# Where the maxima are padded and when the last two chunks are read back, in a five-layer attention kernel

### Which function is being tuned?

```python
def _attn(x, wq, wk, wv, wo, bq, bk, bv, bo):          # causal: layers f0, f1, g0, g1
    q = (x @ wq + bq).reshape(Bb, T, H, hd).transpose(0, 2, 1, 3)   # T=2048, H=16, hd=8
    k = (x @ wk + bk).reshape(Bb, T, H, hd).transpose(0, 2, 1, 3)
    v = (x @ wv + bv).reshape(Bb, T, H, hd).transpose(0, 2, 1, 3)
    att = jnp.einsum('bhqd,bhkd->bhqk', q, k) * hd ** (-0.5)
    att = jnp.where(jnp.tril(jnp.ones((T, T), bool)), att, -jnp.inf)
    att = jax.nn.softmax(att, axis=-1)
    y = jnp.einsum('bhqk,bhkd->bhqd', att, v).transpose(0, 2, 1, 3).reshape(Bb, T, C)
    return y @ wo + bo

def _L0_attn_b_ref(x, Wq, bq, Wk, bk, Wv, bv, Wp):     # full: layer b, no mask
    ...
    scores = jnp.einsum('bnhi,bmhi->bnhm', q, k) / math.sqrt(D)
    out = jnp.einsum('bnhm,bmhe->bnhe', jax.nn.softmax(scores, axis=-1), v)
```

### Which lines change?

GpSimd pads the maxima in the projection, ahead of its stack loads, under a group of semaphores of their own. In the projection SyncE and GpSimd read back only the chunks up to 1. In causal layers SyncE sends its read of chunk 2 after the first of its moves (shifts and writes of results) and that of chunk 3 after the second; GpSimd sends its half of chunk 2 ahead of the first block that it hides, and of chunk 3 ahead of the fifth. In the full layer both send these reads at the start of their attention part.

```diff
-def project_qkv(nc, m, n, first=None, layer=None):
+EARLY = 2
+
+def project_qkv(nc, m, n, buffers, first=None, layer=None):
...
         def _(pool):
...
-            for c in range(1, CHUNKS):
-                load_stacks(pool, c, 1)
+            buffers.pad(nc, m)
+            load_stacks(pool, 1, 1)
 
         @block.sync
         def _(sp):
...
-                    if c and part == 0:
+                    if part == 0 and 0 < c <= EARLY:
                         load_stacks(sp, c - 1, 0)
-            load_stacks(sp, CHUNKS - 1, 0)
...
+    def pad(self, nc, m):
+        padded = m.phase_semaphores("pads")("h_padded")
+        for x in self.layouts:
+            nc.gpsimd.memset(self.maxima[x][:, :, :, :], MASKED).then_inc(padded, 1)
...
-        padded = sem("h_padded")
+        padded = m.named["h_padded"]
...
         @block.gpsimd
         def _(pool):
-            for x in layouts:
-                nc.gpsimd.memset(maxima[x][:, :, :, :], MASKED).then_inc(padded, 1)
             if load_experts:
                 weights = ExpertWeights(nc, m, pool, raw_weights)
+            if not causal:
+                for c in range(EARLY, CHUNKS):
+                    projected["load"](pool, c, 1)
             for k, u in enumerate(on_diagonal):
+                if k % 4 == 0 and k // 4 < CHUNKS - EARLY:
+                    projected["load"](pool, EARLY + k // 4, 1)
...
-            for kind, g in plan.moves:
+            if not causal:
+                for c in range(EARLY, CHUNKS):
+                    projected["load"](sp, c, 0)
+            for k, (kind, g) in enumerate(plan.moves):
                 (shift if kind == "shift" else write)(g)
+                if causal and k < CHUNKS - EARLY:
+                    projected["load"](sp, EARLY + k, 0)
```

More of the change, by code:

```diff
@@ L785, in project_qkv @@
     return {"h": (h_ready, CHUNKS), "high": (high_ready, 2 * CHUNKS), "rest": (rest_ready, 2 * CHUNKS),
-            "v": (v_kept, CHUNKS)}
+            "v": (v_kept, CHUNKS), "load": load_stacks}
 SCAN_KEYS = 512
@@ L1319, in _ @@
                 pool.wait_ge(added, CHUNKS)
-                m.clear(pool, "project", "attention")
+                m.clear(pool, "project", "pads", "attention")
         @block.sync
@@ L1499, in _ @@
                 if y == CLEAR_AT:
-                    m.clear(pool, "project", "attention", "finish")
+                    m.clear(pool, "project", "pads", "attention", "finish")
                 if e == 0 and c >= 2:
@@ L1847, in layer @@
         buffers = AttentionBuffers(nc, ctx, n, not mixing, load_experts)
-        projected = project_qkv(nc, m, n, first=first, layer=number)
+        projected = project_qkv(nc, m, n, buffers, first=first, layer=number)
         attention_heads(nc, m, n, buffers, projected)
```

### What did one profiled run look like?

One profiled execution on the slowest core, in us unless ns is written; L12 is line 12 of the kernel. 1 busy time (PEld: TensorE's weight loads), 2 busy tenths in 40 slices (PEclk: granted clock), 3 DMA queues, 4 the chain that ended last, 5 costly groups with the idle time before them and its releaser, 6 DMA issues. The chain is left out here.

```text
span 3309.4 us, 71725 instructions
## 1 busy us (share of the span) xinstructions
PE 2676.8 (81%) x28144; PEld 1186.6 (36%) x28144; DVE 2563.4 (77%) x3323; ACT 2275.7 (69%) x4368; POOL 568.4 (17%) x1096
## 2 busy tenths in 40 slices
PE   3459999699499994749999999289996996699976
PEld 3322332487233332512222222233332784223325
DVE  5659998477499993769999996489994675699956
ACT  1137898377278984439999999158885674488965
POOL 3033110244131101000000000132101442221001
PEclk8669999699599996869999999689998898799988
DMA  1060000221500001130000000510001213300010
GB/s 31 5 146 27 13 10 10 60 59 42 127 21 14 12 10 45 50 80 8 10 8 8 10 8 10 136 37 15 12 10 41 61 49 78 77 16 12 10 36 26
DMA packets 105438, 119.05 MB, mean 36 GB/s; under 512 B 15063, under 2 KB 83213, under 8 KB 105101
## 3 DMA queue, kind: packets, MB, share of 16 engines
q1 hardware_dynamic: 96460, 96.63, 10.4%
q0 software_dynamic: 4480, 13.90, 2.0%
q10 hardware_dynamic: 4160, 3.93, 0.6%
HBM read 70.31 MB, written 43.78 MB: 34 GB/s over the span
## 5 line engine op out<-in xcount | busy, mean ns | idle before, releaser
L1201 ACT ACTIVATE h_probsf<-h_ps_scoresf 128x512 f32<-128x512 f32 (+3 forms) x1216 | 603.6, 552 | 182.3 <-PE h_ps_scoresf L1151 169.9
L1201 ACT ACTIVATE h_probsg<-h_ps_scoresg 128x512 f32<-128x512 f32 (+3 forms) x1216 | 603.5, 552 | 174.5 <-PE h_ps_scoresg L1151 162.0
L1201 ACT ACTIVATE h_probsb<-h_ps_scoresb 128x512 f32<-128x512 f32 x1024 | 556.3, 596 | 94.3 <-PE h_ps_scoresb L1151 84.3
L1173 PE MATMUL h_ps_valuesf<-h_probsf,v_all 128*9 128x256 f32 (+2 forms) x4608 | 352.1, 378 | 29.1 <-POOL h_probsf L1264 22.3
L1173 PE MATMUL h_ps_valuesg<-h_probsg,v_all 128*9 128x256 f32 (+2 forms) x4608 | 348.1, 374 | 26.0 <-POOL h_probsg L1264 18.6
L1173 PE MATMUL h_ps_valuesb<-h_probsb,v_all 128*9 128x256 f32 x4096 | 318.0, 382 | 9.4 <-ACT h_drainedb L1208 4.9
L1225 DVE TENSOR_REDUCE h_maxima_0b<-h_ps_scanb 128x2 f32<-128x1024 f32 x256 | 292.4, 1216 | 30.9 <-POOL h_maxima_2b L1256 21.5
L1225 DVE TENSOR_REDUCE h_maxima_2b<-h_ps_scanb 128x2 f32<-128x1024 f32 x256 | 292.8, 1216 | 6.7 <-PE h_ps_scanb L1113 6.7
L1113 PE MATMUL h_ps_scanf<-k_stack,q_stack 48*128 48x512 bf16 (+3 forms) x1280 | 218.4, 364 | 74.7 <-DVE h_maxima_0f L1232 47.1
L1225 DVE TENSOR_REDUCE h_maxima_0f<-h_ps_scanf 128x2 f32<-128x1024 f32 x224 | 259.3, 1219 | 23.0 <-PE h_ps_scanf L1113 22.8
L1113 PE MATMUL h_ps_scang<-k_stack,q_stack 48*128 48x512 bf16 (+3 forms) x1280 | 217.2, 361 | 73.8 <-DVE h_maxima_0g L1232 47.3
(11 more groups left out here) (406 smaller groups left out, 4324.3 us busy)
## 6 DMA issues: line engine op xcount, KB each, us to landing
q_stack<-combine_weights SPq DMA_DIRECT2D x64, 256.0 KB, 3.2
q_stack<-in_L_ffn_e_w SPq DMA_DIRECT2D x24, 256.0 KB, 2.8
q_stack<-q_parts SPq DMA_DIRECT2D x20, 256.0 KB, 4.0
k_stack<-k_parts SPq DMA_DIRECT2D x20, 256.0 KB, 8.2
attended<-h_drainedf SPq DMA_DIRECT2D x16, 256.0 KB, 2.2
attended<-h_drainedf SPq DMA_DIRECT2D x32, 128.0 KB, 1.9
attended<-h_drainedb SPq DMA_DIRECT2D x32, 128.0 KB, 1.9
attended<-h_drainedg SPq DMA_DIRECT2D x16, 256.0 KB, 2.2
```

The costliest lines, as they stand in the source:

```text
L1173: last = nc.tensor.matmul(ps_values[32 * j:32 * j + VD, low:high], m.v_all[:, kb, QUAD * quad + j, :], probs[:, (u + j % banks) % RING_P, ...
L1201: nc.scalar.activation(by_head(probs[:, of % RING_P, :], of), by_head(ps_scores[:, of % RING_S, :], of), ACT.Exp, scale=SOFTMAX_SCALE).the ...
```

### How long did it take before?

| | |
|---|---|
| time, median of 3 runs | 3318.35 us (3314.36 to 3318.41) |
| the profiled execution's own time | 3311.18 us |
| its span | 3309.4 us |
| TensorE matmul busy | 2676.8 us (81%) |
| VectorE busy | 2563.4 us (77%) |
| ScalarE busy | 2275.7 us (69%) |
| GpSimd busy | 568.4 us (17%) |
| DMA queue of SyncE | 96.63 MB, 10.4% of 16 engines |

### Faster or slower?

Faster: a run takes 2.2% less time than it did.

The changed kernel takes 3240.39 us (median of 4 runs, 3238.16 to 3244.43), against 3316.36 us (median of 4 runs, 3308.88 to 3318.41) for the kernel before: a ratio of 0.9776, 95% interval 0.9757 to 0.9795. That is 76.0 us off by the medians, and 71.6 us by the spans of the two profiled executions (3309.4 and 3237.8 us). No engine's work has changed: TensorE is busy for 2675.3 us (2676.8 before), ScalarE for 2275.1 us (2275.7), VectorE for 2564.1 us (2563.4). What has shrunk is idle time. In the page's groups of instructions, the exponentials of the causal layers show it; the columns at the end are busy time, mean ns, and idle time of ScalarE ahead of them with what ended most of it.

The account below looks back on a forecast made before the run. The prediction took the kernel to lose time in idle openings of five attention stages, where VectorE waits for late pads. 60 us from four causal layers and 3 from the full layer: 3318.35 - 63 = 3255 us, range 3235 to 3285.

Parts of the forecast that it names:

- the main cause: Opening of each attention stage: VectorE waits for pads behind GpSimd's last stack load, about 21.9 us per causal layer, 21.5 full.
- the step on the full layer: Full layer: its fourth scan needs chunk 3, so only three scans move ahead, gaining some 3 us.
- The wait that was misread: GpSimd's stack loads: the pads are late because GpSimd sits 28.2 us on the write of chunk 3.
- the pads' wait would not come back in full: Causal layers: of 21.9 us only 15 return, as group 0's shift lies in SyncE's queue behind the writes of chunk 3.
- The term that was too small: SyncE's queue, causal layers: one 768 KB load less ahead of the writes of chunk 3 saves 3.7 us at 206 GB/s.
- The term that was missed: Causal layers: shift lands with the writes' end; moved loads of chunks 2, 3 cost GpSimd some 2 us each, mostly hidden.
- its 890 less 3.7 us: Second causal layer: writes of chunk 3 end near 890 us before; 3.7 us less puts the shift near 889.
- its 15 us: Causal layer opening: first exponential moves from after 905 us to near 891, 15 us a layer, 60 for four.
- The way to slower: Second and third shifts queue behind moved loads, stopping scores about 12 us twice per causal layer: 3350 us; slower 0.03.
- the 63 forecast: Whole kernel: gain of 63 us, from 60 in four causal layers and some 3 in the full layer.

### Why was the prediction right on the whole, and where its steps missed?

The prediction was 3255 us (3235 to 3285), faster with 0.94; measured were 3240.39 us. The direction and the main cause were right; two steps inside the sum were wrong in opposite ways, the step on the full layer was wrong, and one wait was misread.

**The main cause.** Each causal layer opened with about 22 us in which VectorE and ScalarE stood still and TensorE hardly worked (0.01, 0.00 and 1.51 us in the second causal layer), because the first scores waited for reads of chunks 2 and 3 that group 0 doesn't use. They did so through two gates in a row: VectorE waited for pads that GpSimd wrote behind its loads of those chunks, and the shift (the row of negated maxima that the first scores read) stood behind SyncE's loads of the same chunks. The second gate was hidden by the first: in the kernel before, SyncE's loads had all but landed when the shift was ready. Taking both loads out of the way brought the first exponential of a causal layer from 64.2 to 47.5 us after the layer's first transpose, four times 16.7 us, 66.7 of the 71.6 us between the two profiled executions. With the pads early and every load in its old place the kernel took 3298.63 us (0.9953 of the time before); with SyncE's loads of chunks 2 and 3 moved behind its first two moves, and GpSimd's loads and pads as before, 3275.05 us (0.9880); with the whole change 3240.39 us (0.9776): neither gate is worth its full gain without the other. With the pads put back behind GpSimd's load of chunk 1 the changed kernel took 3239.01 us, so the pads' place ahead of all loads is not itself the cause; what held them was GpSimd's waits for the writes of chunks 2 and 3.

**The wait that was misread.** The prediction put GpSimd's wait of 28.2 us down to the write of chunk 3. GpSimd waits for three writes in turn, and in the timeline of the second causal layer before, these are its loads of chunks 1, 2 and 3:

```profile
868.11 1.23 POOL L635 DMA_DIRECT2D q_stack<-q_parts  x2 [28.23 <-DMA q_parts<-p_partsf]
879.41 1.11 POOL L635 DMA_DIRECT2D q_stack<-q_parts  x2 [8.97 <-DMA q_parts<-p_partsf]
891.04 1.11 POOL L635 DMA_DIRECT2D q_stack<-q_parts  x2 [9.42 <-DMA q_parts<-p_partsf]
```

The 28.2 us belong to chunk 1, and after the change they are still there (27.7 us). What kept the pads were the two waits behind it, 9.0 and 9.4 us with the loads they belong to. The sum did not use the 28.2 us, so the slip cost it nothing.

**That the pads' wait would not come back in full** was foreseen, and why: of the 21.9 us that VectorE waited in a causal layer the prediction counted 15, since the shift lies in SyncE's queue behind the writes of chunk 3. Measured were 16.7. With the pads alone early, TensorE waited 17.1 us for that shift in the second causal layer. The Trainium skill, "DMA: Bandwidth & Descriptors", section "Queues, rings and completion order", says that each DMA engine consumes a queue's descriptors in ring order; the traces fit that: sent right behind both of SyncE's loads, the shift took 8.5 us (mean) from being sent to the first exponential, and 4.5 us in the kernel before, where they had all but landed. With the pads alone early it took 9.6 us, but there GpSimd's load of chunk 3 was under way as well.

**The term that was too small: when the writes of chunk 3 end.** The prediction priced SyncE's load of chunk 2 by its bytes, 768 KB at 206 GB/s, 3.7 us. Measured is 7.5 us: the writes landed 49.3 us after the layer's first transpose before and 41.8 us after (means of the four causal layers). The load stood among the writes of chunk 3 and first waited for the writes of chunk 2, and SyncE sends in order. Before the change, in the second causal layer (start, us, issuing engine, line):

```profile
873.50 0.54 SPq L624 DMA_DIRECT2D k_parts<-p_partsf  x1
879.14 1.20 SPq L635 DMA_DIRECT2D q_stack<-q_parts  x2
880.38 1.25 SPq L635 DMA_DIRECT2D k_stack<-k_parts  x2
881.68 0.59 SPq L624 DMA_DIRECT2D q_parts<-p_partsf  x1
```

And after:

```profile
853.47 0.66 SPq L627 DMA_DIRECT2D k_parts<-p_partsf  x1
854.18 0.50 SPq L627 DMA_DIRECT2D q_parts<-p_partsf  x1
```

From the second high-part write to the first of the four that follow it took 8.2 us before and takes 0.7 us now: 5.1 us of waiting and 2.5 us of sending the load are gone. Two runs bear it out. The wait alone, put back into the changed kernel without the load, moved the landing of the writes by 6.3 us, though part of that may be GpSimd's load of chunk 2, which the held writes then met; and in the kernel before, moving that one load behind the writes brought them 7.8 us forward and the kernel to 3290.52 us (0.9922). The step priced a transfer where it should have priced a wait in an in-order queue.

**The term that was missed: what the moved loads do to the shift.** The prediction let the shift land with the end of the writes and let the moved loads run hidden. But GpSimd's load of chunk 2 is sent within about a microsecond of the shift, and the shift then took 7.9 us (mean) to the first exponential instead of 4.5. With GpSimd's loads of chunks 2 and 3 put four of its hidden blocks later it took 4.5 us again, and the first exponential came 3.3 us sooner in each causal layer. The Trainium skill, "DMA: Bandwidth & Descriptors", section "Issuing engines are not separate DMA queues", says that transfers sent by different engines run on the same 16 DMA engines and interleave; the trace agrees with those 7.9 and 4.5 us. In the second causal layer, for which the sum was worked out, the writes landed 3.8 us sooner than its 890 less 3.7 us, and the first exponential followed them by 7.6 us where it had 4.7. The two nearly cancel, so that its 15 us came near the 15.9 measured in that layer, and near the mean of 16.7, by luck.

**The full layer: 3 us were forecast, 1.0 came.** The prediction knew that the fourth scan needs chunk 3, and counted as gain the work on the three scans ahead of it. But the keys of chunk 3 landed 7.6 us after the pads. VectorE did the three scans in that time and then waited again, before the change:

```profile
1432.00 3.49 DVE L1225 TENSOR_REDUCE h_maxima_0b<-h_ps_scanb 128x2 f32<-128x1024 f32 x3 [21.52 <-POOL h_maxima_2b L1256]
1440.30 6.88 DVE L1225 TENSOR_REDUCE h_maxima_0b<-h_ps_scanb 128x2 f32<-128x1024 f32 x6 [4.81 <-PE h_ps_scanb L1113]
```

After it, TensorE is seen to wait for the keys themselves:

```profile
1392.52 0.61 PE L1121 MATMUL h_ps_scanb<-k_stack,q_stack 48*128 48x512 bf16 x2 [12.68 <-DMA k_stack<-k_parts]
1401.24 1.04 PE L1121 MATMUL h_ps_scanb<-k_stack,q_stack 48*128 48x512 bf16 x4 [8.12 <-DMA k_stack<-k_parts]
```

The second line of the first fence, idle 4.81 us with the pads long done, was in the trace of before: a wait of 21.5 us was the longest there, not the last. The fourth scan began 60.7 us after the layer's first transpose before and 59.7 us after, and that is the 1.0 us; the same stretch to the first exponential varies from 80.5 to 82.6 us among the kernels run, so even that is not clear of chance. The writes of chunk 3 landed 8.8 us sooner there too, but the reads of chunks 2 and 3 by both engines are now sent together behind them (1380.2 to 1386.0 us), and the last keys came only that 1.0 us sooner; which of these reads costs what was not tested.

**The way to slower**, in which the second and third shifts would stop the scores behind the moved loads for about 12 us each, did not come: from first to last exponential a causal layer takes 361.8 us as before, and in the second causal layer TensorE waits for a landing shift just once, 4.6 us for the first.

**What stays open.** The gain is 13 us more than the 63 forecast: 6.7 us come from the four openings, less 2.0 us in the full layer; 3.9 us lie outside the openings, and 4.4 us between the medians (76.0) and the profiled executions (71.6). The last two have no cause shown; executions of the kernel before lie up to 11 us apart. The pads early with SyncE's loads moved, but GpSimd's left in the projection, was not run, so how much GpSimd's loads add as traffic, beside holding the pads, stays open. The 1.6 us a layer that the later GpSimd loads gave back after the opening were not traced to a cause.

### What carries over to other kernels?

When a stage opens with every computing engine idle, follow the first result back through all its gates before pricing one of them: behind a wait of 22 us stood another of 17, and opening the first alone gave at most a fifth of the gain. In an engine that sends transfers in order, a load whose wait stands among writes costs everything behind it the wait and the sending time (5.1 and 2.5 us here), not its bytes (3.7 us by the forecast); put what is needed late behind what is needed first, also on the other queues. Look for large loads that another engine sends at the moment of a short transfer on the critical path: here one took the shift from 4.5 to 7.9 us.

### What did the runs show of the hardware that was not expected?

A shift of one row for each half of the stack took 4.5 us (mean) from being sent to the first exponential in the kernel before, where little else was moving, and the same 4.5 us behind the writes of chunk 3 in its own queue; it took 7.9 us (mean) when it followed these writes and met a load of 768 KB from GpSimd's queue. A wait of 5.0 us in SyncE's queue, put ahead of four writes, moved the landing of these writes by 6.3 us, with GpSimd's load beside them. TensorE was granted 0.50 of its clock, the lower of its two levels (1.2 GHz), in the 22 us window in which it now works for 12.85 us, and the full clock from 876.0 us on; before the change, with 1.51 us of work in the window of 22 us that answers to it, it stayed at the lower level up to 913.5 us, 17 us later when both are counted from the layer's first transpose.
